# First importance layer in two column groups of TensorE, the projections of batch 0 unbroken, and another order around the q transposes

## What was changed

- `h_mm` issues, for each 128-row chunk of D, two matmuls of 256 tokens in place of one of 512: the first writes partitions 0 to 63 of the bank, the second partitions 64 to 127. `gelu` then works on 128 x 256 in place of 64 x 512, and `imp_mm` is two matmuls of 256 columns over 128 rows (the other half's rows of W2 are zero). The constant b2 leaves the matmul (its row of ones goes too) and comes in as a bias of the gate's exponential; a GpSimd operation negates it.
- Both halves of `h_mm(1)` come before `own_mm(0)`, and the projections of tiles 0 to 3 follow unbroken. The `select` calls move behind tiles 2 and 3, the projections of tiles 4 to 6 are laid between `select`, `qT_mm`, `key_mm` and `scores` by halves, and only tile 7 is left for step 1.
- GpSimd rotates tile 4 before the first two low halves of the gate and up weights, and these are moved back among the `pick` and `rope` calls.
- In each step the q transpose and its copy come before those of the probabilities; tile 0 is normalized before the scores of its step are reduced; four of the six low sums of ScalarE stand one step earlier.

```diff
@@ -123,7 +125,8 @@
         blk = const[:, BLK_AT:BLK_AT + HH]
         identb = sb("identb", [P, KS], BF16)
 
-        hT = sb("hT", [HID + 1, NB, L])
+        hT = sb("hT", [P, NB, L // 2])
+        minus_b2 = sb("minus_b2", [P, 1])
         ahead = sb("ahead", [P, 2, L], BF16)
         rank = sb("rank", [P, NB, NT])
         eg = sb("eg", [P, NB])
@@ -182,12 +185,12 @@
         l_early, l_const, l_qkv, l_table, l_x, l_wo, l_gu, l_dw, l_ds = (
             sem(n) for n in ("l_early", "l_const", "l_qkv", "l_table", "l_x", "l_wo", "l_gu", "l_dw", "l_ds"))
 
-        names = """warm xhi xlo xhi1 xlo1 wqkv_hi wqkv_lo gu_hi gu_lo dw_hi dw_lo lo_sum flagp flag order row identb ones eps half hone h hT impb imp ownp impc iotap rank S2 eg eg1 gate
+        names = """warm xhi xlo xhi1 xlo1 wqkv_hi wqkv_lo gu_hi gu_lo dw_hi dw_lo lo_sum flagp flag order row identb ones eps half mb2 h hT impb imp ownp impc iotap rank S2 eg eg1 gate
             qkv qraw qc qs qr qTp qT selp sel kc ks krep kT kblk gatem vblk maskT
             scores nmax sh pr prTp prT pv rden o oTp oT wo y1 st1 mv1 ve1 rs1 nm1 x1 x1Tp x1T x1lo
             gup sil hidf hhi hlo hlo_dve down z2 y2 y2_pool st2 mv2 sd2 rs2 nm2 x2 x2_last stored""".split()
         s = {n: sem("s_" + n) for n in names}
-        (s_warm, s_xhi, s_xlo, s_xhi1, s_xlo1, s_wqkv_hi, s_wqkv_lo, s_gu_hi, s_gu_lo, s_dw_hi, s_dw_lo, s_lo_sum, s_flagp, s_flag, s_order, s_row, s_identb, s_ones, s_eps, s_half, s_hone, s_h, s_hT, s_impb, s_imp, s_ownp, s_impc, s_iotap, s_rank, s_S2, s_eg, s_eg1,
+        (s_warm, s_xhi, s_xlo, s_xhi1, s_xlo1, s_wqkv_hi, s_wqkv_lo, s_gu_hi, s_gu_lo, s_dw_hi, s_dw_lo, s_lo_sum, s_flagp, s_flag, s_order, s_row, s_identb, s_ones, s_eps, s_half, s_mb2, s_h, s_hT, s_impb, s_imp, s_ownp, s_impc, s_iotap, s_rank, s_S2, s_eg, s_eg1,
          s_gate, s_qkv, s_qraw, s_qc, s_qs, s_qr, s_qTp, s_qT, s_selp, s_sel, s_kc, s_ks, s_krep, s_kT,
          s_kblk, s_gatem, s_vblk, s_maskT, s_scores, s_nmax, s_sh, s_pr, s_prTp, s_prT, s_pv, s_rden, s_o,
          s_oTp, s_oT, s_wo, s_y1, s_st1, s_mv1, s_ve1, s_rs1, s_nm1, s_x1, s_x1Tp, s_x1T, s_x1lo, s_gup, s_sil,
@@ -232,7 +235,7 @@
         X1T_AT = [10, 12, 14, 15, 16, 18, 20, 22]
         STEPS = X1T_AT[-1] + 1
         SUMS = GU_PIECES + DW_PIECES
-        SUMS_AT, FLAG_AT, FLAG_READ = 7, 13, 14
+        SUMS_AT, FLAG_AT, FLAG_READ = [6, 7, 8, 9, 11, 12], 13, 14
 
         def tile_at(step, lag):
             g, odd = divmod(step - lag, 2)
@@ -409,22 +412,23 @@
                 pool.tensor_scalar(nm2[:, g:g + 1], mv2[:, g, 0:1], rs2[:, g:g + 1], -1.0, ALU.mult, ALU.mult).then_inc(s_nm2, 1)
 
 
+            pool.wait_ge(l_early, 16)
+            pool.tensor_scalar(minus_b2[:, :], b2, -1.0, 1.0, ALU.mult, ALU.mult).then_inc(s_mb2, 1)
             pool.wait_ge(s_xhi1, 1)
             pool.tensor_tensor(xT_lo[:, :, seq(1)], xT[:, :, seq(1)], xT_hi[:, :, seq(1)].bitcast(F32), ALU.subtract).then_inc(s_xlo1, 1)
             pool.wait_ge(l_table, 16)
             pool.wait_ge(s_half, 1)
             for g in range(G):
                 rope(g)
-                if g == NT - 1:
+                if g == NT:
                     gu_low(0)
-                    gu_low(1)
-                if g == NT:
                     for c in range(NT):
                         pick(c)
+                    gu_low(1)
+                if g == NT + 1:
                     gu_low(2)
-                if g == NT + 1:
+                if g == NT + 2:
                     gu_low(3)
-                if g == NT + 2:
                     norm1(0)
             for g in range(1, G):
                 if g == G - 1:
@@ -451,7 +455,7 @@
 
             def gelu(b):
                 act.wait_ge(s_h, b + 1)
-                act.activation(hT[0:HID, b, :], h_bank[b][0:HID, :], ACT.Gelu, bias=b1).then_inc(s_hT, 1)
+                act.activation(hT[:, b, :], h_bank[b][:, 0:L // 2], ACT.Gelu, bias=b1).then_inc(s_hT, 1)
 
             def take_imp(b):
                 act.wait_ge(s_impb, b + 1)
@@ -472,7 +476,9 @@
             def gate_exp(b):
 
                 act.wait_ge(s_sel, b + 1)
-                act.activation(eg[:, b:b + 1], sel[:, b, IMP_AT:IMP_AT + 1], ACT.Exp, scale=-1.0).then_inc(s_eg, 1)
+                if b == 0:
+                    act.wait_ge(s_mb2, 1)
+                act.activation(eg[:, b:b + 1], sel[:, b, IMP_AT:IMP_AT + 1], ACT.Exp, scale=-1.0, bias=minus_b2[:, :]).then_inc(s_eg, 1)
 
             def silu(n):
                 b, i = UNITS[n]
@@ -531,15 +537,18 @@
             for g in range(NT):
                 take_qkv(g)
             load_tables(ACT.Exp)
+            take_qkv(NT)
             take_qT(0)
-            take_qkv(NT)
             take_qkv(NT + 1)
+            gate_exp(0)
+            take_qkv(NT + 2)
             take_qT(1)
-            gate_exp(0)
             for step in range(STEPS):
                 if step == 1:
-                    take_qkv(G - 2)
                     take_qkv(G - 1)
+                g = tile_at(step, QT_AT)
+                if g is not None and g > 1:
+                    take_qT(g)
                 k = step - PT_LAG
                 if 0 <= k < NHT:
                     act.wait_ge(s_prTp, k + 1)
@@ -547,9 +556,6 @@
                         act.wait_ge(s_pv, k - 2)
                     act.activation(prT[:, k % 3, :, :], prT_bank[:, :].rearrange("p (c t) -> p c t", c=PAIRS),
                                    ACT.Copy).then_inc(s_prT, 1)
-                g = tile_at(step, QT_AT)
-                if g is not None and g > 1:
-                    take_qT(g)
                 g = tile_at(step, OT_LAG)
                 if g is not None:
                     act.wait_ge(s_oTp, g + 1)
@@ -575,8 +581,8 @@
                     if step == GU_PIECES:
                         act.wait_ge(l_dw, 16)
                     high(dw_hi, dw, step - GU_PIECES, DW_PIECES, s_dw_hi)
-                if SUMS_AT <= step < SUMS_AT + SUMS:
-                    low_sum(step - SUMS_AT)
+                if step in SUMS_AT:
+                    low_sum(SUMS_AT.index(step))
                 g = x1T_at(step)
                 if g is not None:
                     act.wait_ge(s_x1Tp, g + 1)
@@ -678,7 +684,6 @@
                                 hid_halves(n)[0][0:rows, :].bitcast(F32), ALU.subtract).then_inc(s_hlo_dve, 1)
 
             v.memset(warm, 0.0).then_inc(s_warm, 1)
-            v.memset(hT[HID:HID + 1, :, :], 1.0).then_inc(s_hone, 1)
             v.memset(epsc[:, :], EPS).then_inc(s_eps, 1)
 
             dve.wait_ge(l_xT[0], 16)
@@ -727,7 +732,20 @@
                 elif step == KEYS_AT + 1:
                     gates(1)
 
+            def normalize(g):
+
+                pv = pv_bank[:, 0:H * (HD + 1)].rearrange("p (h d) -> p h d", h=H)
+                dve.wait_ge(s_pv, 2 * g + 2)
+                if g >= 2:
+                    dve.wait_ge(s_oTp, g - 1)
+                v.reciprocal(rden[:, g % 2, :], pv[:, :, HD]).then_inc(s_rden, 1)
+                dve.wait_ge(s_rden, g + 1)
+                v.tensor_tensor(o[:, g % 2, :].rearrange("p (h d) -> p h d", h=H), pv[:, :, 0:HD],
+                                rden[:, g % 2, :].unsqueeze(2).to_broadcast([P, H, HD]), ALU.mult).then_inc(s_o, 1)
+
             for step in range(STEPS):
+                if step == NORM_LAG:
+                    normalize(0)
                 if step < NHT:
 
                     k = step
@@ -743,16 +761,8 @@
                     v.tensor_tensor(sh[:, k % 3, :].rearrange("p (q h r) -> p q h r", q=COPIES, h=QH), sc,
                                     peaks.unsqueeze(3).to_broadcast([P, COPIES, QH, KS]), ALU.add).then_inc(s_sh, 1)
                 g = tile_at(step, NORM_LAG)
-                if g is not None:
-
-                    pv = pv_bank[:, 0:H * (HD + 1)].rearrange("p (h d) -> p h d", h=H)
-                    dve.wait_ge(s_pv, 2 * g + 2)
-                    if g >= 2:
-                        dve.wait_ge(s_oTp, g - 1)
-                    v.reciprocal(rden[:, g % 2, :], pv[:, :, HD]).then_inc(s_rden, 1)
-                    dve.wait_ge(s_rden, g + 1)
-                    v.tensor_tensor(o[:, g % 2, :].rearrange("p (h d) -> p h d", h=H), pv[:, :, 0:HD],
-                                    rden[:, g % 2, :].unsqueeze(2).to_broadcast([P, H, HD]), ALU.mult).then_inc(s_o, 1)
+                if g is not None and g > 0:
+                    normalize(g)
                 prepare(step)
                 if step == KEYS_AT - 1:
                     keys(1)
@@ -860,17 +870,21 @@
             def h_mm(b, c):
 
                 pe.wait_ge(l_xT[b], 16)
-                last = mm(h_bank[b][0:HID, :], w1[:, c, :], xT[:, c, seq(b)], start=c == 0, stop=c == DC - 1)
+                for half in range(2):
+                    at = b * L + half * L // 2
+                    last = mm(h_bank[b][half * HID:(half + 1) * HID, 0:L // 2], w1[:, c, :], xT[:, c, at:at + L // 2],
+                              start=c == 0, stop=c == DC - 1)
                 if c == DC - 1:
```

(55 more changed lines are left out.)

## The computation

```python
# B=2, L=512, D=256, 16 query heads, 4 key heads, HD=16, K_SEL=64
imp = (gelu(x @ W1 + b1) @ W2 + b2)[..., 0]          # W1: 256 x 64, W2: 64 x 1
_, idx = top_k(imp, K_SEL); idx = sort(idx)
x_sel = take_along_axis(x, idx[..., None], axis=1)
k, v = split(x_sel @ Wkv, 2)                          # 4 heads of 16
k = rope(k, idx);  q = rope(x @ Wq, positions)        # 16 heads of 16
scores = q k^T * HD ** -0.5;  scores = where(idx > position, -1e9, scores)
attn = softmax(scores) * sigmoid(imp[idx])
x = layernorm(x + (attn @ v) @ Wo)
hdn = silu((x @ gate_w.T) * gate_s) * ((x @ up_w.T) * up_s)      # 704 wide
x = layernorm(x + (hdn @ down_w.T) * down_s)
```

## Baseline

| | |
|---|---|
| median of 3 runs | 115.27 us (114.09 to 116.6) |
| profiled execution, its own time | 115.06 us |
| its span in the trace | 113.3 us |
| busy: TensorE / VectorE / ScalarE / GpSimd | 102.5 / 77.4 / 68.2 / 67.9 us |
| TensorE busy and granted clock from 5 to 9 us | 2.94 of 4.00 us, 1.00 |
| 9 to 16 us | 7.00 of 7.00 us, 1.00 |
| 16 to 26 us | 9.87 of 10.00 us, 1.00 |
| 26 to 36 us | 8.99 of 10.00 us, 1.00 |
| 36 to 48 us | 10.77 of 12.00 us, 0.93 |
| 48 to 60 us | 11.26 of 12.00 us, 0.93 |
| 60 to 74 us | 14.00 of 14.00 us, 1.00 |
| chain of waits, share of the span | TensorE 57%, VectorE 15%, ScalarE 8%, issue 7%, GpSimd 6%, DMA 4% |

### One profiled run, no edit

How to read it: one execution, slowest core, us unless ns; L and a number is a source line. 1 busy time by engine, 2 the same in 40 slices (tenths; PEclk the granted TensorE clock), 3 DMA queues, 4 the chain that set the end, 5 groups by cost and what they waited for, 6 DMA issues and landing times.

```text
span 113.3 us, 2077 instructions
## 1 busy us (share of the span) xinstructions
PE 102.5 (90%) x645; PEld 79.2 (70%) x645; DVE 77.4 (68%) x189; ACT 68.2 (60%) x145; POOL 67.9 (60%) x107
## 2 busy tenths in 40 slices
PE   5979999999969997798998999999999999999920
PEld 2313798576848876477776879987867797899910
DVE  4095856896995999376776786629554676379882
ACT  5015449389779447629686647484545744786870
POOL 7100899956999988978230505222889433699830
PEclk9999999999999999679999999999999999999996
DMA  2999983000000000000000000000000000000244
GB/s 88 244 340 420 405 311 142 6 0 0 0 3 0 3 3 6 0 0 0 0 6 0 0 0 6 0 0 0 0 0 9 0 0 0 0 6 3 93 139 139
DMA packets 3899, 6.71 MB, mean 59 GB/s; under 512 B 1328, under 2 KB 2736, under 8 KB 3632
## 3 DMA queue, kind: packets, MB, share of 16 engines
q1 hardware_dynamic: 3744, 6.43, 16.4%
q10 hardware_dynamic: 144, 0.14, 0.4%
HBM read 5.52 MB, written 1.05 MB: 58 GB/s over the span
## 4 chain that ended last, share of the span: by engine, by line
PE 57%; DVE 15%; ACT 8%; issue 7%; POOL 6%; DMA 4%; POOLq 0%; DVEq 0%; ACTq 0%
PE bank L887 7%; PE bank L980 6%; PE twins L1026 5%; PE twins L1037 5%; PE bank L1006 5%; DMA xT_mem<-xT_dram 4%; PE bank L1037 4%; PE bank L1026 4%; PE bank L964 4%; PE twins L953 3%; PE twins L863 3%; PE bank L898 3%; DVE nmax L739 3%; DVE sh L743 2%; ACT hid_lo L513 2%
## 5 line engine op out<-in xcount | busy, mean ns | idle before, releaser
L287 DVE SCALAR_TENSOR_TENSOR sh<-twins,early,pr 128x512 f32<-128x512 f32 (+1 forms) x12 | 9.0, 750 | 11.2 <-ACT pr L485 11.1
L980 PE MATMUL bank<-vblk,prT 128*128 128x34 f32 x128 | 15.8, 269 | 0.8 <-DVE o L754 0.8
L980 PEld LDWEIGHTS bank<-vblk,prT 128*128 128x128 f32 x128 | 15.6, 192 | 1.2 <-issue 1.0
L548 ACT ACTIVATE prT<-bank 128x512 f32<-128x512 f32 x16 | 9.5, 594 | 7.8 <-PE bank L964 7.7
L485 ACT ACTIVATE pr<-twins,early 128x512 f32<-128x512 f32 (+1 forms) x12 | 8.2, 685 | 9.5 <-PE twins L1037 9.5
L739 DVE TENSOR_REDUCE nmax<-twins 128x8 f32<-128x512 f32 x16 | 11.0, 685 | 3.5 <-PE twins L953 3.4
L397 POOL TENSOR_TENSOR hid_lo<-sh,hid_hi 128x512 fp32r<-128x512 f32 x7 | 9.0, 1294 | 6.1 <-ACT hid_hi L491 6.0
L1026 PE MATMUL twins<-xT_hi,gu_hi 128*128 128x512 f32 x44 | 12.6, 405 | 0.0
L368 POOL TENSOR_SCALAR ve<-mv 128x1 f32<-128x1 f32 x8 | 1.5, 192 | 18.2 <-DVE mv L772 18.0
L565 ACT ACTIVATE pr<-sh 128x512 f32<-128x512 f32 x16 | 10.1, 630 | 3.9 <-DVE sh L743 3.9
L1037 PE MATMUL twins<-xT_lo,gu_hi 128*128 128x512 f32 x44 | 12.0, 391 | 0.0
(11 more groups left out here) (132 smaller groups left out, 248.8 us busy)
## 6 DMA issues: line engine op xcount, KB each, us to landing
ffn_mem<-gu_dram SPq DMA_DIRECT2D x1, 1408.0 KB, 8.5
xT_mem<-xT_dram SPq DMA_DIRECT2D x2, 512.0 KB, 5.6
xT_mem<-x_dram SPq DMA_DIRECT2D x1, 1024.0 KB, 4.9
out_dram<-ffn_mem SPq DMA_DIRECT2D x8, 128.0 KB, 1.7
ffn_mem<-dw_dram SPq DMA_DIRECT2D x1, 768.0 KB, 9.7
wqkv<-wqkv_dram SPq DMA_DIRECT2D x1, 384.0 KB, 5.3
wo<-wo_dram SPq DMA_DIRECT2D x1, 256.0 KB, 6.1
early<-early_dram ACTq DMA_DIRECT2D x1, 134.5 KB, 2.0
```

The lines of the kernel that those rows point to most:

```text
L287: nc.vector.scalar_tensor_tensor(out=hidf[0:rows, n % 3, :], in0=up, scalar=us[0:rows, i:i + 1], in1=sil[0:rows, n % 2, :], op0=ALU.mult, ...
L548: act.activation(prT[:, k % 3, :, :], prT_bank[:, :].rearrange("p (c t) -> p c t", c=PAIRS), ACT.Copy).then_inc(s_prT, 1)
L980: last = mm(pv_bank[:, at:at + 2 * (HD + 1)], prT[:, k % 3, j, :], vblk[:, g // NT, kv, :, :], start=True, stop=True)
```

## Measured

New time over old: 0.9696, so faster.

The changed kernel takes 110.95 us (median of 10 runs, 110.55 to 111.21), against 114.74 us for the kernel before in the same comparison (10 runs, 113.66 to 118.15): a ratio of 0.9696 with a 95% interval of 0.9656 to 0.9736. The profiled execution took 110.82 us, with a span of 109.1 us where before it was 113.3 us. The times of the kernel before lie in two bunches, near 114 us and from 115.2 us up; those of the changed kernel in one. Every ratio in this document leaves out executions more than 1.5% above the shortest of their kernel; where a median is of all executions, the text says how they spread.

A forecast was written before the change was run, and what follows sets the result against it. TensorE and the importance chain bound the start, VectorE and ScalarE pace the attention steps. Terms 2.0 + 0.4 + 0.2 + 0.9 = 3.5 us, of which 3.1 kept: 112.2 us, range 110.2 to 114.4 us.

The forecast's parts named there:

- The column groups run side by side.: Batch 0's first importance layer: two column groups side by side take half of 1.90 us, 0.95 us less.
- The first scores start 2.0 us earlier.: Start of the kernel: importance chain 1.7 us shorter, first scores some 2.0 us earlier, at about 18.8 us.
- Unbroken projections and one less in step 1 save another 0.4 us, and the lead of the start is kept to the end.: Step 1: one projection, not two, ahead of the scores, 0.4 us; the chain behind, without slack, keeps the lead.
- The waits in the attention steps: 0.9 us for the q copy with the clock, 0.2 us for the normalization.: Attention steps: a third of 1.23 us wait and 1.7 us clock loss, 0.9 us; normalizing tile 0 first, 0.2 us.
- The strongest way to the other side: Column groups run one after the other, a new gap lowers the clock again: 118 us; slower by over 2%: 0.05.

## Afterwards

### Why the prediction was right, and which of its terms were off

The prediction was 112.2 us, faster, in a range of 110.2 to 114.4 us; measured were 110.95 us against 114.74 us before. Direction and range held. Its sum was 3.5 us, cut to 3.1, and the kernel gained 3.8 us. It gave 2.4 us to the start of the kernel and 1.1 us to the attention steps. The start was put too high and the steps too low, and the forecast that the lead of the start is kept whole failed, so that the total came near is partly luck.

**The main cause.** Two changes carry the gain: the q transpose and its copy ahead of the probabilities', and the first importance layer in two column groups. Times at full clock below are medians of the executions whose mean granted clock was 0.987 or more. With only the order of q and probabilities put back, the changed kernel took 112.11 us at full clock in place of 110.95 us, 1.2 us more. With only the column groups put back it took 112.75 us, 1.8 us more; and adding the groups to a kernel that had the new attention steps but the old start took it from 111.89 to 110.6 us, 1.3 us less. The q order works through one bank of PSUM that the q tile and the output projection share in the program, so the projection waits for ScalarE's copy of the q tile. With the probabilities' copy (0.6 us) ahead of that one TensorE waited three times, 2.2 us in all; with the q copy ahead it waits once, 0.95 us. The order has a second effect: the kernels with the probabilities first have executions at a lower granted clock, and the others have none (below). Between executions at full clock the whole change is worth 114.03 - 110.95 = 3.1 us. The rest of the 3.8 us fits the longer executions in the median of the kernel before, of which five of ten took 115.27 us or more.

The parts do not add. The new attention steps alone took the kernel from 114.03 to 111.89 us at full clock (2.1 us), the new start alone to 112.16 us (1.9 us), and both together to 110.95 us (3.1 us, not 4.0).

**"The column groups run side by side."** Right. It had been inferred from two row groups in the scores. Batch 1's first layer takes 1.08 us where it took twice 1.07 us. For batch 0 the profiled execution shows 1.39 us, where 0.95 us was forecast; the variants with the old steps and with the old q order show 1.08 and 1.11 us for it. The Trainium skill, page "TensorE: Matmul & The Clock Gate", section "Why this matters for your kernels", says that outputs placed at other PSUM partitions land in distinct column groups, symmetric to row groups that run concurrently; the trace agrees with its 1.08 us.

**"The first scores start 2.0 us earlier."** Mis-sized: 1.36 us (19.40 us, not 18.8). The importance transposes came 1.14 us earlier, not 1.7. Batch 0's layer is 0.44 us of what is missing (it was shortened by 0.51 us in this execution, not 0.95), and gelu 0.1 us (0.68 to 0.47 us, not to 0.4).

**"Unbroken projections and one less in step 1 save another 0.4 us, and the lead of the start is kept to the end."** This step failed. The lead was 1.85 us at step 3 and 0.95 us at step 4, and in the changed kernel the whole start is worth only 0.9 us at the end (111.89 against 110.95 us), where 2.4 us was forecast. With the old attention steps behind it the same start is worth 1.9 us at full clock. The new order of the start brings nothing that was measured. Without the column groups it is a loss of 0.86 us (112.75 against 111.89 us on one chip). With them, the kernel in the old order of TensorE, ScalarE and GpSimd took 110.6 us against 110.95 us; these are two comparisons with the same shortest execution of 110.55 us, so there it is a small loss at most. The traces point the same way: from the first scores to those of step 15 the changed kernel needs 43.15 us and the one in the old order 42.41 us. The reason that the runs and traces show is GpSimd beside VectorE. The rotation of tile 4, now first on GpSimd, ran beside VectorE's value blocks, which took 1.44 in place of 0.42 us (0.7 us net, as the operation ahead of them had been held in the kernel before, 0.56 in place of 0.23 us); with one low half put ahead of that rotation they took 0.89 us and the kernel 110.58 us. And a low half of the weights ran beside VectorE's mask of batch 1, which took 1.48 us in place of the 0.48 us of the old order, on the chain of waits; from step 6 to step 9 the changed kernel needs 11.11 us and the one in the old order 10.14 us. That the mask costs this is read from the traces; no run moved it alone.

**"The waits in the attention steps: 0.9 us for the q copy with the clock, 0.2 us for the normalization."** The mechanism of the q copy was right and its size too small. All changes of the steps together gave 2.3 us against the median of the kernel before (2.1 us at full clock) on the old start, and 1.2 us at full clock on the new start. The forecast looked at one wait of 1.23 us and took a third of it and of the clock's loss, since ScalarE's low sum stays in the chain (a third of 1.23 and 1.7 us is 1.0 us, of which 0.9 us stands in the sum). It missed that the same order had caused two more waits, of 0.34 and 0.40 us, which are gone entirely, and that the low clock goes entirely too. Normalizing tile 0 first removed its wait of 0.83 us, but on the new start it brought nothing at the end: two kernels with the old q order, one with and one without it (and the low sums one step earlier), have shortest runs of 112.0 and 111.95 us. It had won 0.96 us by step 6 and lost it by step 8, where the mask of batch 1 took 1.76 us in place of 0.83 us.

**The clock.** In the trace of the kernel before TensorE was busy 0.77 of 2 us, and the granted clock over the next four microseconds was 0.57, mostly the 1.2 GHz level; the work in this stretch took 1.58 us longer than in the changed kernel. The same kernel's executions at full clock took 114.03 us, and this one 115.06 us with a mean clock of 0.975, so only 1.0 us shows in its time; where the other 0.6 us went stays open. Three kernels have the probabilities first, and each has executions under 0.987: ten of twenty of the kernel before, six of ten with the new start and the old steps, one of four with only the q order put back. Every one of these took longer than any execution of its kernel at full clock. Five kernels have the q tile first, and none of their executions is under 0.987. The times of the first three range over 2 to 3 us, those of the five over 0.7 us at most. So the low clock goes with that order; that it is always the dip behind the second projection is not shown, since only one was traced. Why the same wait does not always lead to it stays open too: two kernels waited 1.50 us at that place, longer than the 1.23 us of the kernel before, and their profiled executions kept 1.00 there.

**The strongest way to the other side**, that the groups run one after the other and a new gap opens, did not come: batch 1's whole layer took 1.08 us, and the granted clock stayed at 1.00.

### What to carry to other kernels

Where two engines hand one buffer around several times in a step, put first the copy that the other engine needs soonest, and count every place where the same order waits, not only the longest one. Here a layer with 64 output rows took half the time in two column groups; that is worth something only where what follows is released by it. Try a reordering that moves a lead forward apart from the rest: here it brought nothing inside a gain of 3%, because it laid work of GpSimd beside short VectorE operations on the critical path. And where a kernel's executions spread, look at the granted clock of each before taking the difference of two medians.

### What the runs showed of the hardware

- Short VectorE operations from SBUF to SBUF with one tensor input were held until the running GpSimd operation ended: two of them took 0.42 us beside an idle GpSimd, 0.89 us with one GpSimd operation beside them and 1.44 us with two. Batch 1's mask shows the same, 0.48 us before and 1.48 us after; it ended 0.3 us behind the GpSimd operation that it had started beside. The Trainium skill, page "GPSIMD Engine Reference", section "Specifications", names SBUF interfaces shared with VectorE, with contention for VectorE instructions in a 2-port mode or with two SBUF inputs; the traces agree, as far as these operations run in such a mode, which they do not show.
- Two matmuls of 64 output rows each, written to the two halves of a bank's partitions, ran side by side: eight passes of 256 columns took 1.08 us where four of 512 columns to one half took 1.9 us.
- The granted clock did not fall in every execution with the same order of work: a wait of 1.50 us went by at 1.00 in two traces, one of 1.23 us was followed by 0.57 in another.
